# Ten products in the ring and a ten-step lag in three gated feed-forwards, and a fold whose first products stand ahead of a split wait

## What was changed

The ring `m_b` holds ten products (`PRODUCTS`). In the three gated feed-forwards the down products run ten steps behind the up products; in the first, plain one they stay eight behind. The ring is indexed by `PRODUCTS` everywhere. Where two steps are due at once, the split of a down-weight tile is done only if the first of them is even, since that step now can be odd.

In the second fold TensorE does the folded products of the first pair at once, then waits for six of the eight token tiles, then makes the pair's value-weight products, then four warming matmuls into bank 0 in place of nine into bank 3 at the head. The wait for all eight tiles comes after the first chained products.

```diff
--- before.py
+++ after.py
@@ -34,7 +34,7 @@
 HID = 4.0
 UNDOWN = 1.0 / (HID * SPLIT)
 UP_W, DN_W = 4 * P, D
-LAG = 8
+PRODUCTS = 10
 HIDS = 4
 RING = 4
 LN_EPS, RMS_EPS = 1e-5, 1e-6
@@ -160,7 +160,7 @@
         ffn_w, at = take(at, [4096])
         ffn_v, at = take(at, [2048])
         ffn_s, at = take(at, [6144])
-        m_b, at = take(at, [LAG, 512])
+        m_b, at = take(at, [PRODUCTS, 512])
         assert at <= 30720
 
         at = 0
@@ -902,13 +902,18 @@
                         ins = pe.transpose(PS[:, 3, (i % 2) * D + k * P:(i % 2) * D + (k + 1) * P], xn[:, i, k * P:(k + 1) * P], ident[:])
                     ins.then_inc(ln.xT_ps, 1)
 
-            pe.wait_ge(*heads_loaded(2, 0))
+            folded(0)
+            x_ready(pe, 4, 5)
             pe_fold_values(6, 0).then_inc(s.e_ps, 1)
+            pe_warm(4, 0)
             for q in range(PAIRS):
-                folded(q)
+                if q:
+                    folded(q)
                 if q:
                     pe_keys2(q - 1)
                 chained(q)
+                if q == 0:
+                    x_ready(pe, 4)
                 values(q)
                 queries(q)
                 if q + 1 < PAIRS:
@@ -1016,8 +1021,6 @@
                 pe.wait_ge(s.xl, NT // 2)
                 pe_rotated()
             else:
-                pe_warm(9, 3)
-                x_ready(pe, 2 * n)
                 pe_fold2()
                 pe_plain()
 
@@ -1449,6 +1452,7 @@
 
         def pe_ffn(n):
             pe, s, f = nc.tensor, ffn, FFNS[n]
+            LAG = lag(n)
 
             def up(c, h, u, to):
                 for k in range(KT):
@@ -1575,9 +1579,13 @@
         def place(n, st):
             return in_order(n).index(st)
 
+        def lag(n):
+
+            return PRODUCTS if n else 8
+
         def finished(n, st):
 
-            final, order = FFNS[n].steps - 1, in_order(n)
+            final, order, LAG = FFNS[n].steps - 1, in_order(n), lag(n)
             if st < final:
                 return [order[st - LAG + 1]] if st >= LAG - 1 else []
             return [order[final - LAG + 1], order[final - LAG + 2]] if st == final else [order[st - LAG + 2]]
@@ -1604,16 +1612,17 @@
 
         def act_ffn(n, begun=0):
             act, s, f = nc.scalar, ffn, FFNS[n]
+            LAG = lag(n)
 
             def high(st):
                 if place(n, st) >= HIDS:
                     act.wait_ge(s.down, downs0(n) + place(n, st) - HIDS + 1)
                 if gated(n, st):
                     act.wait_ge(s.c, f.gated0 + st + 1)
-                    act.activation(hid_part(n, 0, st), m_b[:, st % LAG, :], ACT.Copy).then_inc(s.hi, 1)
+                    act.activation(hid_part(n, 0, st), m_b[:, st % PRODUCTS, :], ACT.Copy).then_inc(s.hi, 1)
                 else:
                     act.wait_ge(s.prod, f.steps0 + st + 1)
-                    act.activation(hid_part(n, 0, st), m_b[:, st % LAG, :], ACT.Copy, scale=plain_down_scale(n, st)).then_inc(s.hi, 1)
+                    act.activation(hid_part(n, 0, st), m_b[:, st % PRODUCTS, :], ACT.Copy, scale=plain_down_scale(n, st)).then_inc(s.hi, 1)
 
             for st in range(f.steps + LAG - 2):
                 c, h, due = st // 2, st % 2, finished(n, st)
@@ -1623,7 +1632,8 @@
                     act.activation(gates_t[0:f.experts, :], PS[0:f.experts, 6:8, :].rearrange("p b c -> p (b c)"), ACT.Copy,
                                    scale=to_hid).then_inc(s.gates, 1)
                 if len(due) == 2:
-                    act_dn_hi(n, due[0] // 2)
+                    if due[0] % 2 == 0:
+                        act_dn_hi(n, due[0] // 2)
                     high(due[0])
                 if begun <= st < f.steps:
                     act_front(n, st)
@@ -1649,23 +1659,25 @@
                 dve.scalar_tensor_tensor(a, t, 1.0, g_ps, ALU.add, ALU.mult).then_inc(s.a, 1)
                 dve.wait_ge(s.u_ps, f.steps0 + st + 1)
                 dve.wait_ge(s.a, f.steps0 + st + 1)
-                dve.tensor_tensor(m_b[:, st % LAG, :], a, u_ps, ALU.mult).then_inc(s.prod, 1)
+                dve.tensor_tensor(m_b[:, st % PRODUCTS, :], a, u_ps, ALU.mult).then_inc(s.prod, 1)
 
         def dve_ffn(n, begun=0):
             dve, s, f = nc.vector, ffn, FFNS[n]
+            LAG = lag(n)
 
             def low(st):
                 dve.wait_ge(s.hi, f.steps0 + place(n, st) + 1)
                 if gated(n, st):
-                    dve.tensor_tensor(hid_part(n, 1, st), m_b[:, st % LAG, :], hid_part(n, 0, st), ALU.subtract).then_inc(s.lo, 1)
+                    dve.tensor_tensor(hid_part(n, 1, st), m_b[:, st % PRODUCTS, :], hid_part(n, 0, st), ALU.subtract).then_inc(s.lo, 1)
                 else:
-                    dve.scalar_tensor_tensor(hid_part(n, 1, st), m_b[:, st % LAG, :], plain_down_scale(n, st), hid_part(n, 0, st),
+                    dve.scalar_tensor_tensor(hid_part(n, 1, st), m_b[:, st % PRODUCTS, :], plain_down_scale(n, st), hid_part(n, 0, st),
                                              ALU.mult, ALU.subtract).then_inc(s.lo, 1)
 
             for st in range(f.steps + LAG - 2):
                 c, h, due = st // 2, st % 2, finished(n, st)
                 if len(due) == 2:
-                    dve_dn_lo(n, due[0] // 2)
+                    if due[0] % 2 == 0:
+                        dve_dn_lo(n, due[0] // 2)
                     low(due[0])
                 if begun <= st < f.steps:
                     dve_front(n, st)
@@ -1675,7 +1687,7 @@
                     dve_dn_lo(n, due[-1] // 2)
                 if st < f.steps and product_first(n, st):
                     dve.wait_ge(s.t, f.steps0 + st + 1)
-                    dve.scalar_tensor_tensor(m_b[:, st % LAG, :], m_t[:, h, :], 1.0, m_a[:, h, :], ALU.add, ALU.mult).then_inc(s.prod, 1)
+                    dve.scalar_tensor_tensor(m_b[:, st % PRODUCTS, :], m_t[:, h, :], 1.0, m_a[:, h, :], ALU.add, ALU.mult).then_inc(s.prod, 1)
                 if due:
                     low(due[-1])
                 if n == 0:
@@ -1702,7 +1714,7 @@
                 pool.wait_ge(s.prod, f.steps0 + st + 1)
                 if st % 2 == 0:
                     pool_gates(n, st // 2)
-                p = m_b[:, st % LAG, :]
+                p = m_b[:, st % PRODUCTS, :]
                 pool.tensor_tensor(p, p, m_g[:, st // 2 % 2, st % 2, :], ALU.mult).then_inc(s.c, 1)
 
 

```

## What the kernel has to compute

```python
x = x + _L0_xattn_ref(_layernorm(x), ctx_512, ...)
x = x + _L0_ffn_ref(_layernorm(x), ...)          # plain, 704 features
x = x + _L1_xattn_ref(_layernorm(x), ctx_512, ...)
x = x + _L1_ffn_ref(_layernorm(x), ...)          # 64 experts of 64, one shared of 64
x = x + _L2_xattn_ref(_layernorm(x), ctx_512, ...)
x = x + _L2_ffn_ref(_layernorm(x), ...)          # self-attention, then 8 experts of 176, one shared of 704
x = x + _L3_xattn_ref(_layernorm(x), ctx_512, ...)
x = x + _L3_ffn_ref(_layernorm(x), ...)          # 16 experts of 176, one shared of 176
# a feed-forward, per expert e with gate w_e (layer 3: silu(g * u) in place of silu(g) * u):
#   y += w_e * ((silu(h @ Wg_e) * (h @ Wu_e)) @ Wd_e)
```

## Where the time went without the edit

| what | before |
|---|---|
| median of three runs | 1249.1 us (1247.31 to 1250.89) |
| the profiled execution | 1249.6 us, span 1247.5 us |
| granted TensorE clock, mean | 0.997 of full speed |
| TensorE matmul busy | 1181.1 us (95%) |
| VectorE busy | 925.2 us (74%) |
| ScalarE busy | 507.3 us (41%) |
| GpSimd busy | 395.0 us (32%) |
| TensorE idle before the first matmul of a down product (line 1504) | 9.9 us |
| TensorE idle before the first matmul of an up product (line 1457) | 3.0 us |
| GpSimd idle before its gate product (line 1706) | 361.5 us, of it 343.9 us ended by the load of gate rows |
| load of a tile's down weights, issue to landing | 4.0 us, median of 80 |

### Profiler output for the unedited kernel

How to read it: one execution, slowest core, us unless ns; L and a number is a source line. 1 busy time by engine, 2 the same in 40 slices (tenths; PEclk the granted TensorE clock), 3 DMA queues, 4 the chain that set the end, 5 groups by cost and what they waited for, 6 DMA issues and landing times.

```text
span 1247.5 us, 21916 instructions
## 1 busy us (share of the span) xinstructions
PE 1181.1 (95%) x8535; PEld 769.5 (62%) x8564; DVE 925.2 (74%) x1718; ACT 507.3 (41%) x1141; POOL 395.0 (32%) x397
## 2 busy tenths in 40 slices
PE   6899999999999999999999989899999988899998
PEld 4664658999745656656666745554565665455556
DVE  3877967676777787778657797887877677767776
ACT  3523460111233333334453336653334353555554
POOL 1540216556314333334003330001533152433331
PEclk9999999999999999999999999999999999999999
DMA  4040140000056444444230000002433100443441
GB/s 149 2 161 22 54 162 19 1 1 2 26 197 160 116 118 113 124 115 118 85 147 1 17 1 1 2 1 60 153 119 118 57 18 1 125 119 118 119 139 52
DMA packets 41542, 97.18 MB, mean 78 GB/s; under 512 B 5446, under 2 KB 18246, under 8 KB 39392
## 3 DMA queue, kind: packets, MB, share of 16 engines
q1 hardware_dynamic: 41440, 95.79, 25.0%
HBM read 94.35 MB, written 1.42 MB: 77 GB/s over the span
## 4 chain that ended last, share of the span: by engine, by line
PE 74%; DVE 16%; issue 3%; ACT 3%; DMA 2%; POOL 1%; SPq 0%; DVEq 0%; ACTq 0%; POOLq 0%
PE PS L1457 9%; PE PS L1459 9%; PE PS L1458 9%; PE PS L1504 5%; PE PS L1505 5%; PE PS L1506 5%; PE PS L1071 3%; PE PS L1089 2%; PE PS L306 2%; PE PS L1268 2%; PE PS L1057 2%; PE PS L1059 2%; PE PS L1058 2%; DVE arena L1660 1%; PE PS L2247 1%
## 5 line engine op out<-in xcount | busy, mean ns | idle before, releaser
L1706 POOL TENSOR_TENSOR arena<-arena,m_g 128x512 f32<-128x512 f32 x142 | 198.4, 1417 | 361.5 <-DMA m_g<-gate_rows 343.9
L1457 PE MATMUL PS<-arena 128*128 128x512 f16 x608 | 230.8, 380 | 3.0 <-DVE arena L1646 2.4
L1459 PE MATMUL PS<-arena 128*128 128x512 f16 x608 | 230.8, 380 | 0.0
L1458 PE MATMUL PS<-arena 128*128 128x512 f16 x608 | 230.7, 379 | 0.0
L1504 PE MATMUL PS<-arena 128*128 128x256 f16 x608 | 165.9, 273 | 9.9 <-DVE arena L1660 8.6
L1506 PE MATMUL PS<-arena 128*128 128x256 f16 x608 | 165.7, 273 | 0.0
L1505 PE MATMUL PS<-arena 128*128 128x256 f16 x608 | 165.7, 273 | 0.0
L1603 ACT ACTIVATE arena<-PS 128x512 f32<-128x512 f32 x112 | 66.8, 597 | 226.5 <-PE PS L1459 224.8
L1660 DVE TENSOR_TENSOR arena<-arena 128x512 f16<-128x512 f32 x142 | 134.7, 951 | 3.5 <-ACT arena L1613 3.4
L1649 DVE SCALAR_TENSOR_TENSOR arena<-arena,PS 128x512 f32<-128x512 f32 x112 | 76.7, 685 | 75.7 <-ACT arena L1603 73.9
L1459 PEld LDWEIGHTS PS<-arena 128*128 128x128 f16 x608 | 59.5, 98 | 72.0 <-issue 0.4
(11 more groups left out here) (282 smaller groups left out, 2228.9 us busy)
## 6 DMA issues: line engine op xcount, KB each, us to landing
w_stage<-in_up SPq DMA_DIRECT2D x80, 256.0 KB, 2.8
m_g<-gate_rows SPq DMA_DIRECT2D x70, 256.0 KB, 4.3
arena<-in_heads SPq DMA_DIRECT2D x16, 1088.0 KB, 6.0
w_stage<-in_down SPq DMA_DIRECT2D x80, 128.0 KB, 4.0
m_g<-gate_rows SPq DMA_DIRECT2D x17, 512.0 KB, 4.0
m_g<-gate_rows SPq DMA_DIRECT2D x6, 448.0 KB, 4.0
m_g<-gate_rows SPq DMA_DIRECT2D x6, 384.0 KB, 4.2
m_g<-gate_rows SPq DMA_DIRECT2D x6, 320.0 KB, 4.4
```

Source lines behind the costliest of these rows:

```text
L1457: pe.matmul(to, w_hi, x_hi, start=(k == 0), stop=False)
L1458: pe.matmul(to, w_lo, x_hi, start=False, stop=False)
L1459: ins = pe.matmul(to, w_hi, x_lo, start=False, stop=(k == KT - 1))
L1706: pool.tensor_tensor(p, p, m_g[:, st // 2 % 2, st % 2, :], ALU.mult).then_inc(s.c, 1)
```

## On the chip

New time over old: 0.9956, so close to no change.

The changed kernel took 1244.16 us (median of six runs, 1243.53 to 1244.87) beside 1248.96 us for the kernel before: ratio 0.9956, 95% interval 0.9941 to 0.997. The medians differ by 4.8 us; the ratio, which is not formed from the two medians alone, stands for 5.5 us. Measured again it took 1243.44 us (7 runs) beside 1250.73 (17 runs): ratio 0.9951 (0.9929 to 0.9973), 7.3 us between the medians and 6.1 by the ratio. So the direction is clear, and the size of the gain is known to one or two us.

What follows compares the result with a forecast made beforehand. TensorE, 95% busy at the full granted clock, was taken to bound the kernel, so only its idle stretches could be won: 1249.1 - 4 (starts) + 1 (ends) - 1.3 (fold) = 1244.8 us, range 1240.5 to 1249.0.

Steps and rivals of the forecast that it cites:

- Four us back at the feed-forwards' starts: Gated feed-forwards' starts: two more steps of up products win some 4 of 8.6 us waited for low parts.
- The reason given for the last feed-forward: Last feed-forward's start: late gates, GpSimd catching up and slower VectorE cause 4.0 us in three waits; more lag helps.
- One us lost at the ends: Feed-forwards' ends: ten closing down products want down weights at a quicker pace; about 1 us charged for all three.
- The strong counter-case: Closing down products outrun their weights, about 2.5 us more lost per end, half the start's gain: 1251 us; slower 0.11.
- Nothing gained in the steady state: Steady steps of the feed-forwards: no gain, since nothing waits there.
- The fold, its chained products 1.4 us earlier with 1.3 kept: Second fold: chained products start near 609.6 instead of 611.01 us; the next links are serial, so 1.3 us kept.

Runs made afterwards that it cites:

- the feed-forward part alone: Kernel before with the ring of ten and ten steps' lag in the three gated feed-forwards, second fold as before: 1248.19 us, ratio 0.9991.
- the fold part alone: Kernel before with the changed second fold, lag and ring of eight kept: 1247.93 us, ratio 0.9992.

## Review

### Why the prediction was right, and which of its steps missed

The kernel was forecast at 1244.8 us (1240.5 to 1249.0, faster) and took 1244.16 us, and 1243.44 when measured again. The direction and the two mechanisms held; the close number is in part luck, as told below. The main cause is that TensorE, which bounds this kernel, stood idle less in two places. In the starts of the gated feed-forwards the two extra steps of up products took away waits of the down products: 1.3 us at the second, 1.4 at the third, 1.4 of 4.0 at the fourth. In the second fold the first chained products started 2.21 us after the last down product instead of 3.81. With the feed-forward part alone the kernel took 1248.2 us and with the fold part alone 1247.9, both beside 1249.75: 1.6 and 1.8 us, 3.4 together, against a forecast of 4.3. By the lengths of the stages in the traces the two parts gave 2.2 and 1.7 us, 3.9 together.

- **Four us back at the feed-forwards' starts: held.** The starts lost 4.1 us of waits. The three feed-forwards became only 0.45, 1.45 and 0.34 us shorter in the two traces, 2.2 us, because 1.5 us was lost again at their ends (next but one point). Averaged over three profiles with the lag of eight and five with ten it is 0.5, 1.2 and 0.2 us, 1.9 in all, spells of half clock included; single profiles of the second feed-forward with the very same code there differ by 1.0 us (264.41 to 265.42), so about 2 us is a rough figure.
- **The reason given for the last feed-forward failed in part.** The forecast put its 4.0 us of waits down to late gates, with GpSimd catching up and VectorE slower beside it, and that more lag would give the chain the time. Of the 4.0, 2.6 stayed in one wait. In the changed kernel GpSimd had begun its gate products 9.2 us before the low part that TensorE waited for. VectorE was late instead: beside GpSimd its operations with two SBUF tensors took up to 1.75 us in place of 0.69. With the first low part put ahead of that step's product the one wait of 2.6 us became three with 2.5 in all, and the kernel took 1244.85 us: no gain that can be seen. VectorE was busy there for 13.8 us without a pause. That VectorE slows beside GpSimd was named in the forecast, though the row that it cited shows the waits alone; that the lag doesn't shorten this was overlooked.
- **One us lost at the ends: right in kind, too small.** The closing runs of down products grew by 2.85, 2.93 and 3.61 us, where two more products at 1.31 us each are 2.62: 1.5 us lost, 1.0 of it in the last feed-forward, which had no wait at its end before. The waits that the profile counts show only 0.4 us of this (0.6, 0.6 and 0 us before, 0.3, 0.8 and 0.6 after), since waits under about 0.15 us are not among them and the matmul behind a wait comes late as well. These waits are for low parts, as at the starts; no run separates the down weights from them. The strong counter-case, 2.5 us more lost at each of three ends because the down weights come too late, did not come about. Its own terms add up to 1249.1 - 2 + 1 - 1.3 + 7.5 = 1254.3 us, not to the 1251 given, so it lay further outside the range than it said.
- **Nothing gained in the steady state: held.** The few waits there are of 0.2 to 0.5 us and make up 0.75 us before and 0.85 after; the steps between them take 3.90 us in both.
- **The fold, its chained products 1.4 us earlier with 1.3 kept: slightly too small.** They came 1.6 us earlier, and all of it was kept: 235.09 us from the second to the third feed-forward with the old fold and 233.42 with the new, neither with a spell of half clock. The split of it was not forecast. With four warming matmuls in place of nine and the old order, the chained products start 1.0 us earlier; with nine and the new order, 0.5 us earlier. The shorter warming is the larger part.
- **Left out altogether: the granted clock.** Every profiled execution but one has between one and four spells of about 3.4 us at 0.50 of the clock, near 360, 744, 1002, 1060 or 1080 us. One near 744 lengthened its stretch by 1.5 to 1.7 us, one near 1002 by 1.5 (70.68 against 69.16), one near 360 by 0.7 to 1.1 (264.74 and 264.94 against 263.86 to 264.06). In the last feed-forward none can be priced: 195.47 us with one near 1080 in the changed kernel, 196.02 without any when it was measured again. The runs of the kernel before had a mean clock of 0.9976 and 0.9974, those of each part alone 0.9974 and 0.9973, those of the changed kernel 0.9993 and 0.9987. A spell costs 1.71 us of clock, or 0.0014 of the span's mean: so the kernel before met about 1.8 in a run and the changed one 0.5 to 0.9, about one fewer, which is an estimate from these means of up to 1.5 us. That is the size of what the sum of the parts, 3.4 us, lacks to the measured 4.8, though their intervals alone would also allow them to add up. Runs at like clocks say the same: at a mean clock of 0.999 or more the kernel before took 1247.3 us (median of 14 runs) and the changed one 1243.9 (11 runs), 3.4 us apart. A straight line of time against mean clock through all 124 runs with a clock on record, one slope for all and a height for each kernel and chip, is an estimate that puts the changed kernel 3.7 and 4.3 us below the one before at equal clock, the feed-forward part alone 1.6 and the fold part alone 2.0, each good to about 1 us (the first measurement set beside the 35 runs of before). So the code gave close to 4 us, and the clock, which the forecast left out, the rest; that it fell in the forecast's favour is luck.

Why both parts together meet fewer spells is open. The four sets of runs with both parts have mean clocks of 0.9987 to 0.9993, the five without both 0.9972 to 0.9976. The changed kernel with nine warmings, or with the first low part early, showed one near 743 us after the same work after which the changed kernel had none, so the place and its work don't decide alone. The Trainium skill says on its page "TensorE: Matmul & The Clock Gate", Part 1, that the hardware watches activity on a schedule which does not restart with the kernel, and that the same kernel therefore differs from run to run. That runs differ agrees with this case: those of the kernel before range from a mean clock of 0.996 to 1.000. That this schedule is the reason no run here shows.

### What to carry to other kernels

A wait that goes from the trace isn't yet time won: compare the length of the stage, over several executions, before giving it a price; here a longer lag took 4.1 us of waits from the starts and gave 1.5 us back at the ends. A longer lag between two products hides a late start, but not an engine between them that lacks throughput in that stretch. Warming matmuls ahead of a serial chain are work on its path once the data has arrived, so count them against the moment of arrival; and where a kernel's gain is a few tenths of a per cent, look at the granted clock of each run before crediting it to the code.

### What the runs showed of the hardware that was not expected

- Spells of 3.4 us at half clock stand in the midst of a kernel that is 95% busy on TensorE. In the 4.4 us from 740.0 us on, just ahead of the one at 744 us, TensorE was busy 2.49 us. The same work, with 2.58 of 4.4 us busy, shows no spell in another execution.
- VectorE beside GpSimd: an operation of 128x512 with both inputs in SBUF takes up to about 1.75 us instead of 0.69 while GpSimd multiplies by the gates; with one input in PSUM it stays at 0.67 to 0.69 us in the whole trace. This agrees with the Trainium skill, "GPSIMD Engine Reference", section 1 (Specifications), which says that the two share SBUF interfaces and contend for instructions with two SBUF inputs.
